# Delta-rule stage: 16 by 16 diagonal blocks inverted on VectorE by way of DRAM, three chunks deep

**Trace summary.** How to read it: one execution, slowest core, us unless ns; L and a number is a source line. 1 busy time by engine, 2 the same in 40 slices (tenths; PEclk the granted TensorE clock), 3 DMA queues, 4 the chain that set the end, 5 groups by cost and what they waited for, 6 DMA issues and landing times. The chain is left out here.

```text
span 1992.0 us, 41625 instructions
## 1 busy us (share of the span) xinstructions
PE 1695.1 (85%) x15969; PEld 1248.4 (63%) x15969; DVE 1166.4 (59%) x2497; ACT 867.9 (44%) x1873; POOL 600.9 (30%) x577
## 2 busy tenths in 40 slices
PE   5898963999999999985669999999855999999980
PEld 3444433998899889873326777667642666666650
DVE  4999983555655565532415577777753454555545
ACT  3777761344443444342435555555321333333324
POOL 0222225313303221101013354544543333333330
PEclk9898985999999999997889999999877999999995
DMA  2232327114222231202440232310150111111117
GB/s 81 93 136 96 125 106 188 57 35 109 77 71 73 84 102 35 66 28 89 140 148 7 75 114 75 114 33 22 41 183 20 48 43 49 46 46 46 46 39 255
DMA packets 124609, 161.36 MB, mean 81 GB/s; under 512 B 34711, under 2 KB 85451, under 8 KB 124299
## 3 DMA queue, kind: packets, MB, share of 16 engines
q1 hardware_dynamic: 109803, 131.69, 21.0%
q0 software_dynamic: 10400, 22.95, 3.7%
q10 hardware_dynamic: 4224, 4.19, 0.6%
HBM read 102.95 MB, written 55.85 MB: 80 GB/s over the span
## 5 line engine op out<-in xcount | busy, mean ns | idle before, releaser
L521 DVE SCALAR_TENSOR_TENSOR conv_y<-conv_in,taps,conv_y 128x512 f32<-128x512 f32 x192 | 165.5, 876 | 20.7 <-ACT conv_y L392 16.1
L2254 ACT ACTIVATE xsT<-pX 128x256 f32<-128x256 f32 x71 | 27.3, 384 | 303.5 <-PE pX L2199 295.7
L2175 POOL DMA_INDIRECT y<-o,idx x71 | 83.6, 1177 | 241.5 <-DVE o L2318 233.8
L1618 PE MATMUL xQ<-late,last 128*128 128x512 f32 x256 | 125.2, 612 | 16.5 <-ACT late L1774 7.8
L2210 PE MATMUL pG<-w_gu,xsT 128*128 x284 | 135.5, 600 | 1.2 <-issue 0.6
L2231 PE MATMUL pD<-late,hT 128*128 x568 | 134.2, 379 | 0.0
L2210 PE MATMUL pU<-w_gu,xsT 128*128 x284 | 134.0, 594 | 0.0
L317 PE MATMUL ps_j<-xnT,w_qkv 128*128 128x512 f32 x256 | 132.9, 657 | 0.0
L1584 POOL TENSOR_TENSOR sc<-sc,den 128x1232 f32<-128x1232 f32 x32 | 72.0, 2250 | 174.6 <-DVE den L2000 174.4
L2231 PEld LDWEIGHTS pD<-late,hT 128*128 128x128 f32 x568 | 102.5, 190 | 11.0
L2314 DVE TENSOR_TENSOR o<-pD,late 128x256 f32<-128x256 f32 x71 | 30.2, 425 | 120.7 <-PE pD L2231 120.7
(11 more groups left out here) (312 smaller groups left out, 4121.6 us busy)
## 6 DMA issues: line engine op xcount, KB each, us to landing
qkvg<-tok SPq DMA_DIRECT2D x8, 2048.0 KB, 6.6
qkvg<-gate SPq DMA_DIRECT2D x8, 1024.0 KB, 8.8
step<-step SPq DMA_DIRECT2D x32, 256.0 KB, 4.3
qk<-qkvg SPq DMA_DIRECT2D x32, 256.0 KB, 5.5
vb<-qkvg SPq DMA_DIRECT2D x32, 256.0 KB
gt<-qkvg SPq DMA_DIRECT2D x32, 256.0 KB
y<-y SPq DMA_DIRECT2D x16, 512.0 KB
xin<-in_x SPq DMA_DIRECT2D x11, 512.0 KB, 3.9
```

The costliest lines, as they stand in the source:

```text
L521: y = nc.vector.scalar_tensor_tensor(conv_y[m % 4][:], conv_in[b][:, m, k:k + BT], taps[:, m, k:k + 1], conv_y[m % 4][:], ALU.mult, ALU.add)
L1618: mm = pe.matmul(Q[:], w_q[:, c, j * P:(j + 1) * P], x1T[:, c, :], start=c == 0, stop=c == KD - 1)
L2175: nc.gpsimd.indirect_dma_start(out=s["y"].rearrange("t p d -> (t p) d"), out_offset=bass.IndirectOffsetOnAxis(ap=idx[j % 8][:, 0:1], axis= ...
```

**Timings so far.**

| what | before |
|---|---|
| time, median of 3 runs | 1991.49 us (1987.32 to 1992.9) |
| the profiled execution: its own time, its span | 1993.81 us, 1992.0 us |
| granted TensorE clock, mean over the span | 0.928 |
| delta stage, first instruction to last activation | 316.9 to 913.4 us |
| busy over the span: PE, DVE, ACT | 1695.1, 1166.4, 867.9 us |
| SyncE's time to issue one DMA in the delta stage, median | 0.43 us |

**Computes.**

```python
def _step(S, inp):
    q_t, k_t, v_t, g_t, b_t = inp
    S = S * jnp.exp(g_t)[..., None, None]
    v_eff = (v_t - jnp.einsum('bhk,bhkv->bhv', k_t, S)) * b_t[..., None]
    S = S + k_t[..., None] * v_eff[..., None, :]
    o_t = jnp.einsum('bhk,bhkv->bhv', q_t, S)
    return (S, o_t)
...
o = o * jax.lax.rsqrt(jnp.mean(o * o, -1, keepdims=True) + EPS) * norm_w
o = o * g_out * jax.nn.sigmoid(g_out)
return x + o.reshape(B, T, DV) @ Wo
```

**Modification.** The inversion starts from 16 by 16 diagonal blocks instead of 2 by 2 ones. The 128 such blocks of a chunk (16 matrices of 8 blocks) are written from PK to DRAM in eight transfers of 64-byte pieces and read back with one block in each partition. VectorE inverts all 128 at once, by three doublings within a partition. The inverses and their transposes go to DRAM in sixteen transfers of 64-byte pieces, into two images of 512 KB whose zeros were written once, and the images are read into T and U. Levels 4 and 5 and the joining stay on TensorE. A chunk now takes three passes of 16 slots: new (up to its inverses), ready (levels 4 and 5, UF, PQ) and tail, so three chunks are in work, and the tail's batches start four slots apart, each by itself. The loads of scores stand behind the read of the images in SyncE's stream.

```diff
+        UNITS, B0 = BATCH * H, 16
+        NB, LANE = P // B0, B0 * B0
+        PK_all = [sb(f"PK{k}_", [P, UNITS, P]) for k in range(2)]
+        U_all, T_all = sb("U", [P, UNITS, HP]), sb("T", [P, UNITS, HP])
...
+        LEVS, SLOTS = (4, 5), 16
+        Z_AT, Y_AT, X_AT = {4: 4, 9: 5}, {7: 4, 10: 5}, {8: 4, 11: 5}
...
-            for c in range(CHUNKS + 1):
+            for c in range(-2, CHUNKS + 1):
                 for f in range(SLOTS):
-                    if c < CHUNKS:
-                        front(f, c, c % 2)
-                    if c:
-                        tail(f, c - 1, (c - 1) % 2)
+                    if 0 <= c + 1 < CHUNKS:
+                        ready(f, c + 1, (c + 1) % 2)
+                    if 0 <= c + 2 < CHUNKS:
+                        new(f, c + 2, c % 2)
+                    for b in G:
+                        n = c - (f < 4 * b)
+                        if 0 <= n < CHUNKS:
+                            tail((f - 4 * b) % SLOTS, n, n % 2, b)
...
         @block.sync
...
+            def diagonals_out(c, par):
+                sp.wait_ge(pk_done, at(c, BATCH - 1))
+                for n in range(NB):
+                    part = slice(n * B0, (n + 1) * B0)
+                    sp.dma_start(lanes[part].rearrange("u (r c) -> r u c", r=B0), PK_all[par][part, :, part]
+                                 ).then_inc(lane_out, 16)
+            def diagonals_in(c):
+                sp.wait_ge(lane_out, (c + 1) * NB * 16)
+                sp.dma_start(N16[:, 0:LANE], lanes).then_inc(n_in, 16)
+            def inverses_out(c):
+                sp.wait_ge(base_done, c + 1)
...
+                for k, t in enumerate((X16, XT16)):
+                    for n in range(NB):
+                        part, lo = slice(n * B0, (n + 1) * B0), n % (NB // 2) * B0
+                        sp.dma_start(image[k, part, :, lo:lo + B0].rearrange("r u c -> u r c"),
+                                     t[part, 0:LANE].rearrange("u (r c) -> u r c", r=B0)).then_inc(img_out, 16)
+            def inverses_in(c):
+                if c:
+                    sp.wait_ge(y6_done, at(c - 1, BATCH - 1))
+                sp.wait_ge(img_out, (c + 1) * 2 * NB * 16)
+                sp.dma_start(T_all[:], image[1]).then_inc(t_in, 16)
+                sp.dma_start(U_all[:], image[0]).then_inc(u_in, 16)
+            def new(f, c, par):
+                if f == 7:
+                    diagonals_out(c, par)
+                if f == 9:
+                    diagonals_in(c)
+                if f == 12:
+                    inverses_out(c)
+                if f == 15:
+                    inverses_in(c)
                     for b in G:
...
                             load_scores(b, c + 1 + b * CHUNKS)
...
         @block.tensor
...
+            def new(f, c, par):
+                if f in (3, 5):
+                    for b in (FIRST, SECOND)[f // 5]:
                         pe.wait_ge(qk_in[b], c * 48 + 48)
...
                         mm.then_inc(qkT_done, 1)
+                if f == 6:
+                    products(c, 1, qkT_sb, lambda pair: lat(c - 1, LEVS[0], pair[1]) if c and pair == FIRST else 0,
+                             kk_half, kk_done)
+            def ready(f, c, par):
...
-                if f == 4:
-                    for b in G:
-                        pe.wait_ge(u0_done, at(c, b))
-                        pe.wait_ge(pq_done, at(c, b))
-                        for k in range(H):
-                            for r in HALF:
-                                mm = pe.matmul(M[b][half(r), 4 * HP + k * HP:4 * HP + (k + 1) * HP],
-                                               U[b][half(r), k, :], con[half(r), C_ID + HP * r:C_ID + HP * r + HP],
-                                               start=True, stop=True)
-                        mm.then_inc(t0_done, 1)
                 if f in Z_AT:
                     lev = Z_AT[f]
                     for b in G:
-                        if lev == 1:
-                            pe.wait_ge(t0_sb, at(c, b))
+                        if lev == LEVS[0]:
+                            pe.wait_ge(t_in, c * 16 + 16)
...
+            def tail(f, c, par, b):
+                if f == 0:
+                    state_keys(c, par, b)
+                if f == 1:
+                    updates(c, par, b)
+                if f == 2:
+                    outputs(c, par, b)
+                if f == 5:
+                    gated_turned(c, b)
+                if f == 6:
+                    projected(c, b)
...
         @block.vector
...
+            def link(ins):
+                steps[0] += 1
+                ins.then_inc(base_step, 1)
+                dve.wait_ge(base_step, steps[0])
...
+            def first_blocks(c):
+                dve.wait_ge(n_in, c * 16 + 16)
+                if c:
+                    dve.wait_ge(img_out, c * 2 * NB * 16)
+                link(nc.vector.tensor_tensor(X16[:, 0:LANE], N16[:, 0:LANE], con[:, C_L2:C_L2 + LANE], ALU.mult))
+                link(nc.vector.tensor_tensor(X16[:, 0:LANE], X16[:, 0:LANE], con[:, C_L1:C_L1 + LANE], ALU.add))
+            def merged_blocks(m):
+                n = B0 // (2 * m)
+                shape, w = [P, m, m, m], n * m * m
+                v = V16[:, 0:w * m].rearrange("p (n i k j) -> p n i k j", n=n, i=m, k=m)
+                wide = W16[:, 0:w].rearrange("p (n i k) -> p n i k", n=n, i=m)
+                def each(left, right):
+                    for q in range(n):
+                        last = nc.vector.tensor_tensor(
+                            v[:, q], left[:, q].unsqueeze(2).broadcast_to(shape),
+                            right[:, q].rearrange("p j k -> p k j").unsqueeze(1).broadcast_to(shape), ALU.mult)
+                    return last
+                link(each(corner(X16, m, 0, 0), corner(N16, m, 0, 1)))
+                link(nc.vector.tensor_reduce(W16[:, 0:w], V16[:, 0:w * m].rearrange("p (w j) -> p w j", j=m), AX_X,
+                                             ALU.add))
+                link(each(wide, corner(X16, m, 1, 1)))
+                link(nc.vector.tensor_reduce(corner(X16, m, 0, 1), v, AX_X, ALU.add, negate=True))
+            def last_blocks():
+                nc.vector.tensor_copy(XT16[:].rearrange("p (r c) -> p r c", r=B0),
+                                      X16[:, 0:LANE].rearrange("p (r c) -> p c r", r=B0)).then_inc(base_done, 1)
+            def new(f, c, par):
...
+                if f == 10:
+                    first_blocks(c)
+                    merged_blocks(2)
+                    merged_blocks(4)
+                if f == 11:
+                    merged_blocks(8)
+                    last_blocks()
```

More of the change, by code:

```diff
@@ L44 @@
 HP = P // 2
[L45 to L49, removed]
+C_LEV = 5 * P
+C_L2 = C_LEV + HP
+C_L1 = C_L2 + 256
+C_BLK = C_L1 + 256
 C_LT = C_BLK + 2
@@ L68, in constants @@
     r, k = np.arange(P)[:, None] % HP, np.arange(HP)[None, :]
[L69 to L73, removed]
+    for n, s in enumerate((16, 32)):
+        at = C_LEV + n * HP // 2
         c[:, at:at + HP // 2] = (r // (2 * s) == k[:, :HP // 2] // s) & (r % (2 * s) >= s)
+    one, other = np.arange(256) // 16, np.arange(256) % 16
+    c[:, C_L2:C_L2 + 256] = -1.0 * ((one % 2 == 0) & (other == one + 1))
+    c[:, C_L1:C_L1 + 256] = one == other
     c[:, C_BLK:C_BLK + 2] = p // XD == np.arange(2)[None, :]
@@ L563, in delta_stage @@
         qkT = per("qkT", [P, 4, P])
-        PK = per("PK", [P, H, P])
-        U = per("U", [P, H, HP])
-        T = per("T", [P, H, HP])
-        Z = per("Z", [P, H, HP // 2])
-        Z6 = per("Z6_", [P, H, HP])
+        UNITS, B0 = BATCH * H, 16
+        NB, LANE = P // B0, B0 * B0
+        of_batch = lambda t: [t[:, b * H:(b + 1) * H, :] for b in G]
+        PK_all = [sb(f"PK{k}_", [P, UNITS, P]) for k in range(2)]
+        U_all, T_all = sb("U", [P, UNITS, HP]), sb("T", [P, UNITS, HP])
+        PK, U, T = [of_batch(t) for t in PK_all], of_batch(U_all), of_batch(T_all)
+        Z = per("Z", [P, H, HP // 2])
+        Z6 = U
+        N16 = sb("N16", [P, LANE + B0])
+        X16 = sb("X16", [P, LANE + B0])
+        XT16 = sb("XT16", [P, LANE])
+        V16 = sb("V16", [P, B0 * B0 * B0 // 8])
+        W16 = sb("W16", [P, HP])
         late = turn("late", [P, 2])
@@ new lines, in _ @@
+            for k, t in enumerate((U_all, T_all)):
+                sp.dma_start(image[k], t[:]).then_inc(img_set, 16)
+            def diagonals_out(c, par):
[7 more added lines that the diff above has]
+                sp.dma_start(N16[:, 0:LANE], lanes).then_inc(n_in, 16)
@@ L665, in front @@
                             load_gates(b, 0)
-            def tail(f, c, par):
-                if c == CHUNKS - 1:
+            def tail(f, c, par, b):
+                if c + 1 == CHUNKS:
                     return
                 if f == 1:
[L671 to L687, removed]
+                    sp.wait_ge(w_done, at(c, b))
+                    load_values(b, c + 1)
+                if f == 7:
```

(231 more changed lines are left out.)

267 lines of the change are left out of this document (57 added, 210 removed).

**Effect.** Change in run time: -2.3%.

| what | before | after |
|---|---|---|
| time, median | 1990.61 us (1987.32 to 1992.9) | 1944.55 us (1940.23 to 1948.99) |
| ratio, 95% interval | | 0.977 (0.9743 to 0.9797) |
| span of the profiled execution | 1992.0 us | 1944.0 us |
| delta stage, first instruction to last activation's start | 316.9 to 913.4 us | 313.9 to 865.2 us |
| from one chunk's T to the next, mean of seven | 66.7 us | 56.7 us |

The account below looks back on a forecast made before the run. The prediction took a ring through DRAM, 50 us a chunk, to bound the delta stage. Filling, six full passes and draining gave 510 instead of 597 us; less a few microseconds of gain for in-order waits, 1910 us, range 1862 to 1978.

Parts of the forecast that it names:

- leaves some 42 us a chunk: Delta stage, TensorE: its 62.5 us busy less 18.5 of products and about 2 of transposition leaves some 42 us a chunk.
- a ring through DRAM: Delta stage: keys follow the preceding chunk's images in SyncE's stream, images follow their own PK; bounds a chunk at 50 us.
- four copies into T in a window of 66 us: Delta stage before the change: four copies, one for each batch, fall into 66 us, so a chunk takes about 66 us.
- took off 20.5: TensorE's relief a chunk: three products over three levels, 18.5 us, and the first transposition, about 2.
- Writing out the inverses: Transfer of a chunk's inverses to DRAM in 4096 pieces, about 11 us.
- VectorE's inversion: VectorE's inversion of a chunk's diagonal blocks, 9 us with its waits.
- the images and scores: Transfers of 1 MB of images and 2 MB of scores a chunk, about 12 us.
- VectorE was put at 34 us a chunk: VectorE in the delta stage: less inversion work, plus an estimated 9 us of block arithmetic, about 34 us, under TensorE.
- Six steady passes at 50: Delta stage: six full passes of 50 us each.
- Filling: Start of the delta stage: two filling passes of about 60 and 50 us.
- draining: End of the delta stage: about 100 us to drain.

**Why the prediction was right on the side and too high on the gain.**

The prediction was 1910 us, with 1862 to 1978 as its range; measured were 1944.55. The side and the range held, the gain was 46 us and not 81.

**Main cause of the measured gain.** The delta stage was bound by TensorE and still is. Taking three of five levels and the first transposition off it, in an order of three passes a chunk, shortened the interval between chunks from 70.0 us to 58.1 in the steady passes. The relief alone did not: with the three levels simply left out of the kernel before, the steady interval was 68.0 us and the kernel 1.7% faster, since TensorE then waits 7.8 us a chunk and its clock falls to about 0.83. A steady pass of the changed kernel is about 50 us of TensorE's work at full clock, 2.4 of one wait, 4.0 lost to the lower clock behind it and 1.7 of smaller waits. Of the 69.8 us that seven intervals won, some 25 went back at the ends of the stage: T of the first chunk comes 18.0 us later, and the drain is 6.5 us longer.

**The step that failed: "leaves some 42 us a chunk" for TensorE (its busy time less the products taken off), and so a ring through DRAM as the limit at 50 us.** Steady passes took 58.1 us, and TensorE set them. With five unread products of 64 x 256 put where TensorE waits, the kernel went to 0.9636 of the time before, from 0.977, and the pass to 54.1 us, by what the clock had cost. With the trips through DRAM left out after the first chunk, the steady pass fell by 1.2 us only, and two passes without a fall of the clock account for that. The step was wrong in three places:

- TensorE's own work is about 50 us a pass and not 42. The pass with the unread products is 54.1 us at full clock; less their 2.4 and some 1.7 of waits (TensorE was busy 220.9 of 228 us there), 50 remain. Some 4.5 of the 8 us were missing at the start: the prediction counted four copies into T in a window of 66 us, took that for a chunk's length, and took TensorE's 62.5 us busy in a stretch of 65 for a chunk's work. In the settled passes a chunk took 70.0 us, and TensorE was busy 67.0 of the 69.5 between two copies into batch 0's T (462.7 to 532.2 us). The other 3.5 are relief: 17 us went off a chunk (67 to 50) where the prediction took off 20.5. It summed the products' rows, whose neighbours overlap at their ends. And it missed that the tail's products now run one batch at a time: eight instructions of the output projection take 1.99 us, where sixteen took 3.72 in the kernel before. Seven such kinds add about 3.6 us by their durations, but these overlap too: from start to start the projection's eight take 1.9 and the sixteen took 3.65. How the 3.5 divide was not measured.
- No term stood for the clock. A wait of 2.39 us in each pass, for the gated output of batch 2, is followed by about 9 us at 1.2 GHz, which cost about 4 us. Before the change TensorE had no wait there, and the clock of the middle stretches was 0.97 to 1.00; with the products of levels 1 to 3 left out of that kernel, waits of 4.8 us a chunk for the gated output opened. The Trainium skill, "TensorE: Matmul & The Clock Gate", section "HAM oscillation — how this bites in real kernels", describes a matmul loop that falls to the lower clock again in every tile because of a wait in it; the trace agrees, with 0.91 or 0.92 in every steady stretch, and 1.00 once the wait was filled. The fall is not certain: with the trips left out, two passes with the same wait kept the full clock.
- The wait itself, 2.4 us, comes from the order of work on ScalarE, by the trace: eight copies of 0.38 us to UF stand ahead of that batch's squares. The reversed order was not run. VectorE's block arithmetic ends just then too, but with its doublings left out the wait stayed 2.39 us.

**The ring's parts were sized to within a few microseconds, its role was wrong.** Writing out the inverses was put at 11 us and took 9.3; VectorE's inversion was put at 9 with its waits and took 9.3 (565.8 to 575.1 us); the images and scores were put at 12 and took some 15 (the images' read is issued at 584.4 us, the last keys at 592.4, and keys land 7.0 us after their issue in the median). But T then lies in its buffer some 12 us before TensorE reads it. The ring showed only where the pipeline fills: without the trips the first two intervals between chunks were 44.4 and 52.4 us instead of 51.9 and 54.6. VectorE was put at 34 us a chunk and was busy 38 of 57, still under TensorE.

**The sum.** The stage was predicted at 510 us and took 551. Six steady passes at 50 were predicted, and the last six took 345.3: 45 us more. Filling was put at 110 and took 99 (47.2 and 51.9), draining at 100 and took 106.8. The two small errors nearly cancel; the pass is the whole miss.

**What to carry to other kernels.**

When work is taken off the engine that binds, look at what that work had covered: here bare relief of 17 to 19 us of products a chunk won 2 us in the steady passes, because the waits they had filled opened and TensorE's clock fell, and it took a new order of the work to win 12. Leave the filling interval out of the mean from which a steady pass is read: it was 47.2 us where the others had 70.0. Count the busy engine's remaining time per pass with the pass's own length, and put a term for its clock wherever a wait appears in every pass. A detour through DRAM of some 34 us (553.8 to 588) was free in the steady passes of this pipeline, three chunks deep, but it is paid when the pipeline fills.

**What the runs showed of the hardware.**

- The same wait of 2.39 us cost about 4 us through the clock in one pass and nothing in the next (with VectorE's doublings left out: 3.67 and 2.08 us for the same 32 instructions). Work that nobody reads, 2.4 us of it in each pass, made the kernel 27 us shorter by its times over the same kernel before: (0.977 - 0.9636) x 1990.61.
- In 64-byte pieces, 4096 of them in sixteen transfers went to DRAM within 9.3 us, most of it SyncE's time to issue: 7.9 us, and 1.7 us from an issue to its landing.
- GpSimd and VectorE took longer side by side. The scaling of keys on GpSimd took 604 ns in the kernel before and 1022 ns on average after: in the pass from 588.5 us two of its four runs, beside VectorE's scan and beside the block arithmetic, took 1.61 and 1.27 us, and the other two 0.60. The scan went from 1216 to 1445 ns. The Trainium skill, "GPSIMD Engine Reference", section "1. Specifications", says that GpSimd shares its way to SBUF with VectorE and contends with instructions that read two inputs from SBUF; the rows fit that, and no run here took the two apart.
